# A decoder layer: splitting the next stage's context and weights within the last projection tile, and another order of the first instructions

**Profiler page.** One profiled execution on the slowest core, in us unless ns is written; L12 is line 12 of the kernel. 1 busy time (PEld: TensorE's weight loads), 2 busy tenths in 40 slices (PEclk: granted clock), 3 DMA queues, 4 the chain that ended last, 5 costly groups with the idle time before them and its releaser, 6 DMA issues. The chain is left out here.

```text
span 2373.7 us, 43002 instructions
## 1 busy us (share of the span) xinstructions
PE 2286.5 (96%) x15597; PEld 1751.0 (74%) x15597; DVE 1480.7 (62%) x3725; ACT 1174.3 (49%) x3108; POOL 876.3 (37%) x890
## 2 busy tenths in 40 slices
PE   7999999989999999989999979999999989999998
PEld 6888888878888888868888857888788854444443
DVE  6987874336565555552332269888888846555554
ACT  3444454335555555641111179888988832222221
POOL 3666773213333333300000057656665612222221
PEclk9999999999999999999999979999999999999999
DMA  6766666664444444363434464544545382111110
GB/s 249 244 242 241 245 229 234 218 228 136 145 150 154 154 152 147 105 253 89 133 89 133 107 167 110 134 122 128 165 105 141 89 290 118 45 45 45 45 45 36
DMA packets 196851, 350.63 MB, mean 148 GB/s; under 512 B 86109, under 2 KB 133777, under 8 KB 193457
## 3 DMA queue, kind: packets, MB, share of 16 engines
q1 hardware_dynamic: 192112, 330.03, 44.1%
q10 hardware_dynamic: 4529, 17.85, 2.0%
HBM read 234.97 MB, written 112.86 MB: 147 GB/s over the span
## 5 line engine op out<-in xcount | busy, mean ns | idle before, releaser
L1647 ACT ACTIVATE x_prob<-x_prob,x_least 112x375 f32<-112x375 f32 x512 | 308.5, 605 | 45.9 <-DVE x_least L1729 44.6
L1709 POOL TENSOR_TENSOR x_prob<-x_prob,x_inverse 112x375 f32<-112x375 f32 x128 | 110.4, 863 | 555.1 <-DVE x_inverse L1734 555.1
L1729 DVE CUSTOM_DVE_ANT_0 x_prob<-x_score,x_hide 112x375 f32<-112x375 f32 x512 | 272.8, 543 | 42.8 <-issue 39.8
L1855 PEld LDWEIGHTS x_turned_p<-x_ident,x_prob 112*125 112x125 f32 x1536 | 245.7, 192 | 52.9 <-issue 9.3
L138 PE MATMUL a_acc<-a_w_high,a_x_high 128*128 128x512 f32 x672 | 267.2, 398 | 6.4 <-DVE a_w_rest L214 6.4
L964 ACT ACTIVATE s_prob<-s_biased,s_least 112x112 f32<-112x112 f32 x512 | 193.1, 378 | 156.9 <-DVE s_least L1071 154.6
L1855 PE MATMUL x_turned_p<-x_ident,x_prob 112*125 112x112 f32 x1536 | 254.2, 275 | 13.9 <-ACT x_probT L1641 7.5
L140 PE MATMUL a_acc<-a_w_high,a_x_rest 128*128 128x512 f32 x672 | 262.6, 391 | 0.0
L139 PE MATMUL a_acc<-a_w_rest,a_x_high 128*128 128x512 f32 x672 | 262.2, 390 | 0.0
L1029 POOL TENSOR_TENSOR s_scaled<-s_prob,s_inverse 112x448 f32<-112x448 f32 x128 | 136.6, 1067 | 306.6 <-PE s_turned_p L1154 254.3
L1837 PE MATMUL x_score<-x_k,x_q 96*112 96x376 f32 x512 | 214.3, 422 | 11.0 <-PEq L2264 8.8
(11 more groups left out here) (179 smaller groups left out, 5581.2 us busy)
## 6 DMA issues: line engine op xcount, KB each, us to landing
s_ctx<-in_ctxT SPq DMA_DIRECT2D x16, 1504.0 KB, 6.8
i_raw<-in_w_inner SPq DMA_DIRECT2D x22, 1024.0 KB, 7.8
x_q<-cross_q SPq DMA_DIRECT2D x96, 224.0 KB, 5.1
x_k<-cross_kT SPq DMA_DIRECT2D x96, 188.0 KB, 3.4
a_xin<-x_T SPq DMA_DIRECT2D x28, 512.0 KB, 4.2
cross_kT<-s_k2T SPq DMA_DIRECT2D x16, 752.0 KB
ffn_gate_up<-i_result ACTq DMA_DIRECT2D x22, 512.0 KB, 5.2
i_raw<-in_w_down SPq DMA_DIRECT2D x8, 1408.0 KB, 8.0
```

The costliest lines, as they stand in the source:

```text
L1647: act.activation(tile, tile, ACT.Exp, bias=least[u % RING][:, j:j + 1], scale=-1.0, accum_out=total[u % RING][:, j:j + 1]).then_inc(exp_do ...
L1729: dve.tensor_tensor_reduce(out=prob[u % RING][:, j, :], in0=score[h % SCORES][0:S, 0:S2], in1=hide[:, :], scale=-SCALE, scalar=-NEG, op0=A ...
L1855: ins = pe.transpose(turned_p[bank][0:SC, c, 0:S], prob[u % RING][:, j, c * SC:(c + 1) * SC], ident[0:S, 0:S])
```

**Timings so far.**

| what | value |
|---|---|
| median of 3 runs | 2374.62 us (2373.28 to 2375.04) |
| the profiled execution's own time | 2375.44 us |
| its span in the profile | 2373.7 us |
| mean granted clock of TensorE | 0.985 |
| TensorE matmuls (PE), busy | 2286.5 us, 96% |
| VectorE (DVE), busy | 1480.7 us, 62% |
| ScalarE (ACT), busy | 1174.3 us, 49% |
| GpSimd (POOL), busy | 876.3 us, 37% |

**Reference program.**

```python
def reference(x, ctx_4096, ...):           # x: 16 x 112 x 1024, ctx: 16 x 375 x 1024
    x = x + attn(layernorm(x), w_qkv, q_ln, k_ln, w_out)        # 32 heads of 32, ALiBi, causal
    x = x + xattn(layernorm(x), ctx, w_q, w_k, w_v, w_out, mask)  # 8 key/value groups
    x = x + ffn(layernorm(x), w_gate, w_up, w_down)             # values and weights rounded to 8 bits

def attn(h, ...):
    qkv = clip(h @ w_qkv.T, -8, 8)
    q, k, v = split(qkv, 3)
    q, k = layer_norm(q) , layer_norm(k)   # each with gain and shift
    probs = softmax(where(causal, q @ k.T * scale + alibi, -inf))
    return (probs @ v) @ w_out.T

def xattn(q, k, v, ...):                   # k and v: the context
    query, key, value = q @ w_q.T, k @ w_k.T, v @ w_v.T
    ...
```

**Patch.** Four things are altered. Memory: the gain, shift, transposed tile and raw integer buffers are allocated between the two sets of weights, next to the set that is out of use in the last third, and the buffers of the next stage are put in another order, so that the raw context, its first pair of parts and its weights lie in this stretch. Order at the end: the context and its weights are split within the last projection tile, by the same engines as before; the small identity matrix is loaded later. Order at the start: the first two chunks of the first weights are split between the steps of the first two tiles. Table: a square root whose result nobody reads is computed by ScalarE ahead of the first one that counts.

```diff
 class SelfAhead: __init__
-            self.ident = mem("s_ident", [P, P], F32)
-            self.bias_sb = mem("s_bias", [S, H, S], F32)
             self.kv_raw, self.kv_rest = raw_and_rest(nc, given_up, "kv_w", [P, KC, 2 * KV])
+            self.kv_high = mem("kv_w_high", [P, KC, 2 * KV], F32R)
             self.qkv0 = mem("s_qkv0", [S, 3, D], F32)
             self.craw = mem("s_ctx", [P, KC, S2P], F32)
-            self.cp = [mem(f"s_ctx_parts{i}", [P, 2, KC, S2P], F32R) for i in range(2)]
-            self.kv_high = mem("kv_w_high", [P, KC, 2 * KV], F32R)
+            cp0 = mem("s_ctx_parts0", [P, 2, KC, S2P], F32R)
+            self.bias_sb = mem("s_bias", [S, H, S], F32)
+            self.ident = mem("s_ident", [P, P], F32)
+            self.cp = [cp0, mem("s_ctx_parts1", [P, 2, KC, S2P], F32R)]
...
+    def take_ctx_high(self, pool, at, j):
+        rows = slice(2 * j, 2 * j + 2)
+        pool.tensor_scalar(self.cp[at.i][:, 0, rows, :], self.craw[:, rows, :], 1.0, 1.0, ALU.mult, ALU.mult).then_inc(self.ctx_high[at], 1)
+
+    def take_ctx_rest(self, dve, at, j):
+        rows = slice(2 * j, 2 * j + 2)
+        dve.wait_ge(self.ctx_high[at], self.ctx_high.count(at, short=3 - j))
+        dve.tensor_tensor(self.cp[at.i][:, 1, rows, :], self.craw[:, rows, :], as32(self.cp[at.i][:, 0, rows, :]), ALU.subtract).then_inc(self.ctx_rest[at], 1)
...
+    def load_ident(self, sp):
+        sp.dma_start(self.ident[:, :], self.consts["ident"]).then_inc(self.ident_in, 16)

 projections_block
             w_raw[i], w_rest[i] = raw_and_rest(nc, ctx, f"a_w{i}", [P, KC, D])
+            if i == 1:
+                gain, shift = mem("a_gain", [P, D], F32), mem("a_shift", [P, D], F32)
+                whole_xT = mem("a_xT", [P, KC, P], F32)
+                raw_blocks = [mem(f"i_raw{n}", [P, INNER], F32) for n in range(2)]
...
 SyncE
                 if g == SLOTS - 1:
+                    sp.wait_ge(integers.whole_done, len(items))
+                    following.load_ident(sp)
                     following.load_rest(sp)
 ScalarE
             act.wait_ge(eps_done, 1)
+            act.activation(mv[1][:, 2:3], eps[:, 0:1], ACT.Sqrt)
             root(act, 0, 0)
+            splits[0].round(act, 0, 1)
             copy_xT(0)
             take_high(0)
             act.dma_start(xT[0, :, :], ...)
+            splits[0].round(act, 1, 2)
             root(act, 0, 1)
-            splits[0].round(act)
+            splits[0].round(act, 2)
...
                     integers.store_scales(act, turned, scale_rows)
+                    following.split.round(act)
 GpSimd
+                if g == SLOTS - 1:
+                    pool.wait_ge(shifted, NORMED)
+                    pool.wait_ge(xT_stored, 16 * TILES)
+                    pool.wait_ge(rest_done, TILES)
+                    pool.wait_ge(multiplied, NORMED)
+                    pool.wait_ge(integers.whole_done, len(items))
+                    pool.wait_ge(following.ctx_loaded[At(0, 0)], 16)
+                    for j in range(4):
+                        following.take_ctx_high(pool, At(0, 0), j)
 VectorE
             measure_x(0)
             normalise_x(0)
+            splits[0].rest(dve, 0, 1)
             measure_x(1)
+            splits[0].rest(dve, 1, 2)
             normalise_x(1)
-            splits[0].rest(dve)
+            splits[0].rest(dve, 2)
...
+            for j in range(4):
+                following.take_ctx_rest(dve, At(0, 0), j)
+            following.split.rest(dve)
             clip(SLOTS - 1)

 self_attention_block
-            split.round(act)                           # ScalarE
-            ready_ctx(At(0, 0))                        # GpSimd
-            for j in range(4):
-                prepare_ctx(At(0, 0), j)
-            for j in range(4):                         # VectorE
-                prepare_ctx(At(0, 0), j)
-            split.rest(dve)
```

More of the change, by code:

```diff
@@ L295, with __init__ @@
 class Integers:
-    def __init__(self, mem, psum, sem, late, kinds, items, round_up, ident):
+    def __init__(self, mem, psum, sem, late, kinds, items, raw_blocks, round_up, ident):
+        self.raw = raw_blocks
         self.kinds, self.items, self.round_up, self.ident = kinds, items, round_up, ident
@@ L304, in __init__ @@
         wide = max(kind["wide"] for kind in kinds.values())
-        self.raw = [mem(f"i_raw{i}", [P, most * P], F32) for i in range(2)]
         self.whole = mem("i_whole", [P, most, P], BF16)
@@ L450, in __init__ @@
         self.ctx_loaded = Signal(sem, "s_ctx_in", dma=True)
+        self.ctx_high = Signal(sem, "s_ctx_high", per=4)
+        self.ctx_rest = Signal(sem, "s_ctx_rest", per=4)
+    def take_ctx_high(self, pool, at, j):
[5 more added lines that the diff above has]
+        dve.tensor_tensor(self.cp[at.i][:, 1, rows, :], self.craw[:, rows, :], as32(self.cp[at.i][:, 0, rows, :]), ALU.subtract).then_inc(self.ctx_rest[at], 1)
     def load_first(self, sp):
         at = At(0, 0)
-        sp.dma_start(self.ident[:, :], self.consts["ident"]).then_inc(self.ident_in, 16)
         for n in range(2):
@@ L571, in projections_block @@
         xin = [mem(f"a_xin{i}", [P, D], F32) for i in range(2)]
-        whole_xT = mem("a_xT", [P, KC, P], F32)
         result = [mem(f"a_result{i}", [P, D], F32) for i in range(2)]
-        gain, shift = mem("a_gain", [P, D], F32), mem("a_shift", [P, D], F32)
         ident, ident16 = mem("a_ident", [P, P], F32), mem("a_ident16", [P, P], BF16)
@@ L580, in projections_block @@
         turned = psum("a_turned", [P, KC, P])
-        integers = Integers(mem, psum, sem, late, kinds, items, round_up, ident16)
+        integers = Integers(mem, psum, sem, late, kinds, items, raw_blocks, round_up, ident16)
         ident_in, ident16_in, eps_done = sem("a_ident_in"), sem("a_ident16_in"), sem("a_eps_done")
@@ L872, in self_attention_block @@
         qk_loaded, v_loaded, ctx_loaded = ahead.qk_loaded, ahead.v_loaded, ahead.ctx_loaded
-        ctx_high = Signal(sem, "s_ctx_high", per=4)
-        ctx_rest = Signal(sem, "s_ctx_rest", per=4)
+        ctx_rest = ahead.ctx_rest
         turn_done = Signal(sem, "s_turn")
@@ L1010, in ready_ctx @@
                 pool.wait_ge(kv_done[part_of(at - 2, KV_ITEMS, KV_ITEMS - 1)], kv_done.count(part_of(at - 2, KV_ITEMS, KV_ITEMS - 1)))
-            def prepare_ctx(at, j):
-                rows = slice(2 * j, 2 * j + 2)
-                pool.tensor_scalar(cp[at.i][:, 0, rows, :], craw[:, rows, :], 1.0, 1.0, ALU.mult, ALU.mult).then_inc(ctx_high[at], 1)
-            ready_ctx(At(0, 0))
-            for j in range(4):
-                prepare_ctx(At(0, 0), j)
             def body(at, first, last):
@@ L1031, in body @@
                     if g + 2 in CTX_TAKEN and not last:
-                        prepare_ctx(at + 1, CTX_TAKEN.index(g + 2))
+                        ahead.take_ctx_high(pool, at + 1, CTX_TAKEN.index(g + 2))
             straight(pool, B, body)
@@ L1049, in take_turned @@
                 ins.then_inc(turn_copied[u], 1)
[L1051 to L1054, removed]
             def copy_k_rest(at, j):
@@ L1108, in body @@
                     if g in CTX_TAKEN and not last:
-                        prepare_ctx(at + 1, CTX_TAKEN.index(g))
+                        ahead.take_ctx_rest(dve, at + 1, CTX_TAKEN.index(g))
             straight(dve, B, body)
```

**Outcome.** The edit hardly moved the run time (-0.34%).

| what | before | changed |
|---|---|---|
| median of 7 runs each | 2374.88 us (2373.07 to 2375.23) | 2365.80 us (2364.89 to 2369.29) |
| ratio | | 0.9966, 95% interval 0.9956 to 0.9976 |
| the profiled execution's own time | 2375.44 us | 2365.80 us |
| its span | 2373.7 us | 2364.0 us |
| mean granted clock of TensorE | 0.985 | 0.989 |

The change makes the kernel faster by 8.1 us by the ratio (0.0034 x 2374.88 us), 5.7 to 10.4 us by its interval. In the two profiled executions the spans differ by 9.7 us.

The account below looks back on a forecast made before the run. The prediction took TensorE, busy over 96% of the span, as the bound, so only idle gaps could be won: 3.1 + 3.2 + 0.6 = 6.9 us, 2374.6 - 6.9 = 2367.7 us, range 2365.2 to 2370.4 us.

Parts of the forecast that it names:

- The first product would start near 14.4 us: Program start: weights off the first product's path and an early root table load start it 3.1 us sooner than 17.53 us.
- Later weight chunks would keep pace: Program start: later weight chunks should not delay TensorE, because a chunk's products outlast its split; no separate gain.
- Both splits, of the context and of its weights, would fit into VectorE's idle time: End of projection stage: 8.4 us of VectorE splitting fits its 9.81 us idle before the last clip, without delaying it.
- the late landing of the weights: Projection stage's end: context weights landing at 525 us delay products by 4.7 us, giving 2376.2 us; slower had chance 0.03.
- The removed wait for the weight rest is worth 3.2 us: Projection stage's end: first context product no longer waits for the weight rest and follows the first scores, saving 3.2 us.
- With a shorter gap ahead, some context products run at the higher clock, for 0.6 us: After the projection stage: some of twelve context products spaced 0.33 us run at the higher clock, an estimated 0.6 us.
- The 3.1 us at the start survive: Start to end of kernel: the first product's 3.1 us should last, since the stages behind both gaps are TensorE-bound.
- The forecast of 6.9 us: Whole kernel: the sum of 3.1, 3.2 and 0.6 us saved, with chance 0.84 of being faster.

**Why the time fell as forecast, and which step missed.**

The main cause of the measured 8.1 us (5.7 to 10.4 us) is two waits of TensorE, taken off the path that sets the end, in a kernel where TensorE is busy for 96% of the span. At the start the first product came at 14.37 us instead of 17.53 us, 3.16 us sooner. At the change to the self-attention stage, TensorE no longer waited 3.19 us for the rest of the context weights. Each half alone was tried: the new start alone gained 4.0 us (1.9 to 6.2 us), the early split alone 5.5 us (3.1 to 7.6 us).

- *The first product would start near 14.4 us, once the weights were off its path and the load of the square root's table off the chain.* Right: it started at 14.37 us and waited for GpSimd's part of the activations alone. Without the early square root it started at 15.55 us, so the weight order gives 2.0 us and the table 1.2 us on top of it.
- *Later weight chunks would keep pace.* Right, with less to spare than the forecast saw: ScalarE waited for three chunks to land (1.03, 0.49 and 0.23 us), and one subtraction on VectorE took 2.53 us instead of 1.22 us. TensorE waited for none of it.
- *Both splits, of the context and of its weights, would fit into VectorE's idle time ahead of the last clip, its last instruction of the projection stage.* Right: 9.81 us of idle time less 8.4 us of work, and 1.58 us were left. The clip was not delayed, so the late landing of the weights that was named as the strongest way to the other side did not happen.
- *The removed wait for the weight rest is worth 3.2 us.* Right: the wait of 3.19 us is gone from the traces, and the context products follow the first scores at once.
- *With a shorter gap ahead, some context products run at the higher clock, for 0.6 us.* This step missed, in size and in kind. It was put in as a fixed gain. In one execution of the changed kernel the clock stayed at 1.00 behind the stage change and the clock's part was 2.58 us. In a second execution of the same kernel it fell to 0.50, twelve products ran at half pace, as many as before, and the part was 0.36 us. With the early split alone it fell too. So the early split does not decide it.
- *The 3.1 us at the start survive.* In one execution only in part, and again for the clock. The products begin at half pace, and how many of them go slowly differs: in the two executions of the changed kernel full pace came at about 20 us and at 17.67 us, and of the 3.16 us and 3.41 us by which the first product came sooner, 2.08 us and 3.39 us were left at the last clip. With TensorE kept busy by extra transposes until the first product, all products went at full pace and the clip came 5.09 us ahead of the kernel before.

The forecast of 6.9 us thus came close because its two waits were sized from rows: together they gave 3.16 + 3.19 = 6.35 us. The clock's terms, which it had as 0.6 us, were of both signs: in the first traces of the two kernels -1.08 us at the start, +2.58 us at the stage change and +1.69 us in the last tile, 3.19 us in all; in the second trace of the changed kernel -0.02, +0.36 and 0.00 us. That 0.6 us lies between the two sums is luck. The 1.69 us come 2.4 ms into the program, where nothing was changed, and they come and go in both kernels: the two last tiles are 14.57 us apart in the kernel before and in the second trace of the changed one, and 12.88 us apart in the first trace of the changed one and in the kernel before with six more products at the barrier.

The times show the same. The fourteen executions of the changed kernel took 2364.9 to 2365.8 us at a mean granted clock of 0.989 (four of them), 2366.6 to 2367.5 us at 0.987 (five) and 2368.1 to 2369.3 us at 0.985 or 0.986 (five). All four at 0.989 are of the first seven; the second seven came out at a gain of 6.9 us (4.3 to 9.5 us). In 35 executions of the kernel before, the mean clock is 0.983 to 0.987; whether the change makes the high clock more frequent is not shown.

What decides whether the clock falls at the stage change stays open. It fell in six of the eight traces that were taken, and making the idle stretch ahead of it 1.34 us shorter in the kernel before did not prevent it and left the time the same (ratio 0.9998, 0.9989 to 1.0008). The chip does not settle it: on one chip the clock fell in the second trace of the changed kernel and stayed up without the early root, though which chip gave the first trace is not on record. The Trainium skill, "TensorE: Matmul & The Clock Gate", Part 1, says that the window in which TensorE's activity is watched is "free-running" and does not reset when a kernel starts. The two traces of one kernel agree with that, full pace at about 20 us in one and at 17.67 us in the other.

**What to carry to other kernels.**

Work that a stage does first, for its own operands, may fit on the same engines into the last tile of the stage before, as here: look for the idle time ahead of the last instruction there (here 9.81 us for 8.4 us of work) and for addresses that are already out of use. At a program's start, order each engine's work by what the first product needs, and load a function table while the first transfer is under way. When a change moves work around gaps of TensorE, count the removed waits, and keep the clock's part apart as a spread (here 3.0 us between the spans of two executions of the changed kernel): with one trace of each kernel it looks like a part of the change, and only a second trace of the same kernel shows that it comes and goes.

**What the runs showed of the hardware.**

- The clock of TensorE behind one and the same idle stretch of 3.09 us stayed at 1.00 in one execution and fell to 0.50 in another of the same instructions. Eight traces, in which the last clip is that of the projection stage:

| kernel | first product, us | full pace from, us | last clip of the stage, us | clock behind the stage change |
|---|---|---|---|---|
| before | 17.53 | 21.0 | 522.21 | fell to 0.50 |
| changed | 14.37 | about 20 | 520.13 | stayed at 1.00 |
| changed, second trace | 14.12 | 17.7 | 518.82 | fell to 0.50 |
| before, with the new start alone | 14.00 | 17.0 | 518.43 | fell to 0.50 |
| changed, with the old start | 17.43 | 20.9 | 522.04 | fell to 0.50 |
| changed, without early root | 15.55 | about 20.8 | 521.07 | stayed at 1.00 |
| before, shorter gap at the barrier | 17.36 | 21.7 | 522.46 | fell to 0.50 |
| changed, TensorE kept busy at the start | 13.99 | the first | 517.12 | fell to 0.50 |

- The granted clock of the profile reads 1.00 from the first microsecond, while products are 0.43 us apart up to some 17 to 22 us and 0.23 us later. At the program's start the spacing of the matmuls tells the level, and the clock column does not.
- A subtraction of VectorE that started at 12.88 us, while GpSimd was in its own subtraction (11.97 to 14.32 us), took 2.53 us instead of 1.22 us. The Trainium skill, "SBUF — State Buffer", section "SBUF: two separate sides", describes such a pair: a VectorE operation with two inputs and a GpSimd operation that reads the same memory share one pair of ports, and the one that comes second blocks until the first is done. The trace agrees: it ended 1.09 us behind GpSimd's end.
